# Additions of the mixes moved from GpSimd to VectorE, matmuls with unread results added, and calls reordered, in a fused attention and RWKV layer

## The chip, the cores and the metric

The kernel runs on one core of a Trainium2 chip, in float32. The metric is the device time of one execution in microseconds; lower is better. Runs are compared by their median.

## What is computed

Eight batches of 256 rows by 512 columns go through two layers. Cut to what matters (L0 is attention without a softmax, L1 an RWKV-6 layer over the 256 rows, with 32 heads of 16 channels):

```python
# L0
theta_x, phi_x, g_x = conv1x1(theta, x).T, conv1x1(phi, x_2), conv1x1(g, x_2).T
W = jnp.einsum('bnc,bcm->bnm', theta_x, phi_x) / phi_x.shape[-1]
x = batch_norm(conv1x1(w, W @ g_x)) + x
# L1
xa = _ln(x, ln1_w, ln1_b)
sx = jnp.concatenate([state[:, i0 + 1][:, None], xa[:, :-1]], axis=1) - xa
t = jnp.tanh((xa + sx * maa_x) @ maa_w1).reshape(B, L, 5, -1)
mw, mk, mv, mr, mg = einsum('blfd,fdc->blfc', t, maa_w2)
xw = xa + sx * (maa_w + mw)        # and xk, xv, xr, xg: the five mixes
w = jnp.exp(-jnp.exp(time_decay + jnp.tanh(xw @ decay_w1) @ decay_w2))
r, k, v, g = xr @ Wr.T, xk @ Wk.T, xv @ Wv.T, silu(xg @ Wg.T)
# per step: a = k v^T; out = r (faaaa * a + s); s = a + w * s
x = x + head_norm(outs) * g @ Wo.T
xc = _ln(x, ln2_w, ln2_b)          # then two more mixes with the row before
x = x + sigmoid(xr2 @ fWr.T) * (square(relu(xk2 @ fWk.T)) @ fWv.T)
```

## The kernel before

Every engine has its own program of named pieces, and an `iteration(i)` written out by hand (L607 to 658 TensorE, L923 to 960 ScalarE, L1317 to 1364 VectorE, L1440 to 1454 GpSimd, L282 to 288 the DMA queue) sets their order. A piece takes a batch number: `b0` is batch i, `b1` batch i-1 and so on, so that one iteration holds the front of one batch, the middle of the one before and the tail of the one before that. The `a_` pieces are L0, the first norm, the mixes and the five projections; the `b_` pieces are the recurrence; the `c_` pieces are the output projection, the second norm and the last three projections. The queues are strict: a piece that waits holds up all that is behind it on its engine.

**The mixes.** `a_mix(a, step)` runs five times per batch, in the order w, k, v, r, g. TensorE writes m into PSUM (L394), VectorE computes (m + maa) * sx, four instructions of 128x256, into `xmix` (L1045), and GpSimd adds xa to it in place, two instructions of 128x512 (L1393). The semaphore `mix_scaled` counts halves that VectorE has done, `mix_ready` the halves that GpSimd has done. TensorE's `a_decay` waits for the first mix, `a_key`, `a_value`, `a_receptance` and `a_gate` for the second to the fifth; `xmix` has three slots for the five.

**The recurrence** is cut into blocks and done in 17 chunks of 128x512. Of each, a product is made (`b_prod`: the first three on VectorE, L1069 and L1075, the 14 others on GpSimd, L1403), TensorE sums it over heads with a matmul (L483), and VectorE weighs it with v (`b_weigh`, L1137) and reduces it (L1143), with an addition to `yint` at the end of a level (L1148). There are three buffers of products and two PSUM banks. Between levels R and K are scaled (`b_update_r` on VectorE L1107, `b_update_k` on GpSimd L1415) by products of the decays (`b_wprod`, L1092). Then come the sums over blocks (`b_sums`), a scan (`b_scan`) and the reads of the states (`b_reads`).

**The tail.** `b_normed` (L1209, L1213) writes y over the tile that `c_value` of the batch before reads, and so waits for its `fv_mm`. `c_gate` is L1223, `c_x2` L1230 to 1234, `c_rstd` on GpSimd L1383 and L1385, `c_z` L1242, `c_shift` L1251 and L1255, `c_shift_r` L1264. TensorE's `c_key` (L401 into PC) waits for the last instruction of L1255. `c_out` is L1274 and L1276.

**GpSimd's order.** A mix of batch i-2 or i-3 stands between the chunks of batch i-4 in its queue: `a_mix(b2, 0)` ahead of the next batch's first chunk, `a_mix(b3, 1)` behind chunk 6, `a_mix(b3, 2)` behind chunk 14. `c_rstd` stands behind chunks 2 and 6.

Of the kernel before, what the change touches and what calls it, by code (L numbers as in the profile page):

```python
# [10 lines left out]
P = 128  # L11
# [10 lines left out]
def build_xattn_rwkv(nc, x_d, ctx_d, shift_d, s0_d, chan_d, bnv_d, theta_b_d, pgb_d, thetaT_d, pgT_d, ww_d,  # L22
# [23 lines left out]
    LAGS = 5  # L46

    with ExitStack() as ctx:
# [191 lines left out]
        def _(sp):  # L240
# [41 lines left out]
            def iteration(i):  # L282
                b0, b1, b3, b4 = (batch(i, n) for n in [0, 1, 3, 4])
                load_x(b1)
                store(b4)
                load_ctx(b0)
                bring_x1(b3)
                keep_x1(b1)
# [6 lines left out]
        def _(pe):  # L295
            def a_phi_g(s):
                if s is None:
                    return
                pe.wait_ge(ctx_in, 16 * (s + 1))
# [60 lines left out]
            def a_turn(s):  # L360
                if s is None:
                    return
                pe.wait_ge(z1_ready, s + 1)
# [47 lines left out]
            def a_decay(a):  # L411
                if a is None:
                    return
                pe.wait_ge(mix_ready, 10 * a + 2)
# [86 lines left out]
            def b_sums(u, t):  # L501
                if u is None:
                    return
                pe.wait_ge(vrow_ready, 4 * (u + 1))
# [14 lines left out]
            def b_reads(u, t):  # L519
# [5 lines left out]
                for ct in range(CT):  # L525
                    pe.matmul(CH[:, t * C + ct * P:t * C + (ct + 1) * P], yint[:, ct * L + t * P:ct * L + (t + 1) * P],
                              ident[:], start=(ct == 0), stop=False, is_transpose=True, skip_group_check=True)
                pe.wait_ge(st_ready, 4 * (TT * u + t + 1))
# [18 lines left out]
            def c_turn_y(c, t):  # L547
                if c is None:
                    return
                pe.wait_ge(yn_ready, TT * c + t + 1)  # L550
# [4 lines left out]
            def c_wo(c, t):  # L555
                if c is None:
                    return
                pe.wait_ge(yg_ready, TT * c + t + 1)
# [7 lines left out]
            def c_turn(c, t):  # L566
                if c is None:
                    return
                pe.wait_ge(z2_ready, TT * c + t + 1)
                turn_rows_half(sqb, t, PC, z2_turned)  # L570

            def c_key(c, half):
                if c is None:
                    return
                pe.wait_ge(xk2_ready, c + 1)
# [31 lines left out]
            def iteration(i):  # L607
                b0, b1, b2, b3, b4 = (batch(i, n) for n in [0, 1, 2, 3, 4])
                a_receptance(b2, 1)
                a_att(b1)  # L610
# [6 lines left out]
                c_value(b4, 0)  # L617
                a_gate(b2, 0)
                a_turn(b1)
                a_gate(b2, 1)  # L620
# [12 lines left out]
                a_mix(b1, 1)  # L633
                b_chunks(b2, 5, 7)
                a_decay2(b1)
                b_chunks(b2, 7, 8)
                a_mix(b1, 2)
                b_chunks(b2, 8, 9)
                a_key(b1, 0)
                b_chunks(b2, 9, 11)  # L640
                c_turn(b3, 0)
# [866 lines left out]
```

## Time and profile before

| | |
|---|---|
| three runs | 983.77 us median (978.49 to 983.92) |
| the profiled execution | 985.67 us, its span 983.9 us |
| TensorE busy | 879.4 us (89%) |
| VectorE busy | 649.8 us (66%) |
| ScalarE busy | 353.4 us (36%) |
| GpSimd busy | 309.6 us (31%) |
| mean granted TensorE clock | 0.954 |

Busy shares are means over the whole span. A piece of the pipeline is bound by one engine or another, so the profile is read stage by stage. A duration is from the start of an instruction to its end; consecutive instructions of an engine overlap a little, which is why starts lie a little closer than the durations.

### The profile page before, as it was taken

What the parts mean: (1) busy time and instruction counts of PE and PEld (TensorE: products, weight loads), DVE (VectorE), ACT (ScalarE), POOL (GpSimd) and SP (SyncE); (2) the same over time, 40 slices, a digit from 0 to 9 for tenths busy, and PEclk for the clock granted to TensorE, in tenths of its full rate; (3) what the DMA queues carried; (4) which work ended last, traced back from release to release, by engine and by line L of the source; (5) the groups of instructions that cost most, each with busy time, mean ns of one, the idle gap of its engine ahead of it and who ended that gap; (6) DMA issues with size and microseconds to landing.
All of it is one profiled execution on the core that took longest, in us unless ns stands there. A gap on an engine that the chain in (4) does not pass through costs nothing.

```text
span 983.9 us, 16101 instructions
## 1 busy us (share of the span) xinstructions
PE 879.4 (89%) x6370; PEld 574.4 (58%) x6370; DVE 649.8 (66%) x1109; ACT 353.4 (36%) x714; POOL 309.6 (31%) x281
## 2 busy tenths in 40 slices
PE   5499689989999899989999899989999899876958
PEld 3277358736865477635866477635865476524534
DVE  3523793799548974599557974699548974695451
ACT  0221213732446223632445324532445226312621
POOL 2121471066102830057101830067102830170000
PEclk8679899999999999999999999999999999988889
DMA  9501000200003000030003000030001000100010
GB/s 314 219 1 50 16 0 4 85 1 1 1 1 107 1 1 2 1 107 1 2 1 88 20 1 2 2 107 1 2 1 65 1 1 2 44 0 2 2 43 22
DMA packets 16587, 32.50 MB, mean 33 GB/s; under 512 B 2176, under 2 KB 3840, under 8 KB 16512
## 3 DMA queue, kind: packets, MB, share of 16 engines
q1 hardware_dynamic: 13888, 29.89, 9.2%
q10 hardware_dynamic: 2624, 1.58, 0.5%
q8 instruction: 51, 0.84, 0.3%
q14 instruction: 24, 0.20, 0.1%
HBM read 23.08 MB, written 8.39 MB: 32 GB/s over the span
## 4 chain that ended last, share of the span: by engine, by line
PE 64%; DVE 21%; issue 8%; ACT 4%; POOL 2%; DMA 0%; DVEq 0%; ACTq 0%; POOLq 0%
PE PB L401 20%; PE PC L407 11%; PE PC L401 6%; DVE av L1137 4%; PE CH L483 4%; PE PA L394 3%; PE CH L536 3%; PE PA L306 3%; DVE wprod L1092 3%; PE CH L516 3%; DVE xmix L1045 2%; PE PA L344 2%; DVE y L1223 2%; PE CH L356 1%; PE PB L375 1%
## 5 line engine op out<-in xcount | busy, mean ns | idle before, releaser
L1393 POOL TENSOR_TENSOR xmix<-xmix,xa 128x512 f32<-128x512 f32 x80 | 96.8, 1231 | 339.2 <-DVE xmix L1045 339.2
L483 PE MATMUL CH<-prod,ones 128*128 128x512 f32 x272 | 148.0, 644 | 27.9 <-POOL prod L1403 22.6
L1403 POOL TENSOR_TENSOR prod<-RA,K 128x512 f32<-128x512 f32 x112 | 138.7, 1261 | 29.8 <-DVE RA L1107 14.7
L483 PEld LDWEIGHTS CH<-prod,ones 128*128 128x128 f32 x272 | 45.6, 195 | 93.3 <-POOL prod L1403 57.8
L1045 DVE SCALAR_TENSOR_TENSOR xmix<-PA,chan,sx 128x256 f32<-128x256 f32 x160 | 66.2, 476 | 45.3 <-PE PA L394 45.3
L845 ACT ACTIVATE st<-av,half 32x512 f32<-32x512 f32 x64 | 74.5, 1164 | 30.7 <-DVE av L1182 29.2
L1137 DVE TENSOR_TENSOR av<-CH,vT 128x512 f32<-128x512 f32 x112 | 76.3, 681 | 8.6 <-PE CH L483 8.4
L1143 DVE TENSOR_REDUCE yred<-av 128x64 f32<-128x512 f32 (+2 forms) x112 | 76.9, 686 | 3.9
L1173 DVE SCALAR_TENSOR_TENSOR av<-CH,half,av 128x128 f32<-128x128 f32 (+1 forms) x64 | 17.5, 337 | 84.0 <-ACT av L833 84.0
L401 PE MATMUL PC<-sqb,sq_fWk 128*128 128x256 f32 x256 | 63.2, 404 | 9.5 <-DVE sqb L1255 9.5
L401 PEld LDWEIGHTS PC<-sqb,sq_fWk 128*128 128x128 f32 x256 | 51.2, 203 | 23.1 <-DVE sqb L1255 12.4
L562 PE MATMUL PC<-sq_Wo,y 128*128 128x512 f32 x128 | 58.1, 598 | 4.7 <-DVE y L1223 4.7
L401 PE MATMUL PB<-xmix,sq_Wv 128*128 128x256 f32 x256 | 59.9, 388 | 0.0
L401 PE MATMUL PB<-xmix,sq_Wk 128*128 128x256 f32 x256 | 59.5, 387 | 0.0
L407 PE MATMUL PC<-sq_fWr,sxc 128*128 128x512 f32 x128 | 59.5, 613 | 0.0
L407 PE MATMUL PC<-sq_fWv,y 128*128 128x512 f32 x128 | 58.8, 603 | 0.0
L401 PE MATMUL PB<-xmix,sq_Wr 128*128 128x256 f32 x256 | 58.8, 383 | 0.0
L401 PE MATMUL PB<-xmix,sq_Wg 128*128 128x256 f32 x256 | 57.8, 379 | 0.0
L401 PEld LDWEIGHTS PB<-xmix,sq_Wk 128*128 128x128 f32 x256 | 49.8, 195 | 13.7 <-issue 3.6
L401 PEld LDWEIGHTS PB<-xmix,sq_Wv 128*128 128x128 f32 x256 | 48.4, 194 | 9.2 <-issue 3.0
L401 PEld LDWEIGHTS PB<-xmix,sq_Wg 128*128 128x128 f32 x256 | 48.0, 190 | 9.4 <-issue 3.5
L738 ACT ACTIVATE K<-PB 128x512 f32<-128x512 f32 x16 | 8.8, 595 | 124.4 <-PE CH L356 116.8
(139 smaller groups left out, 1420.7 us busy)
## 6 DMA issues: line engine op xcount, KB each, us to landing
ctx_t<-in_ctx SPq DMA_DIRECT2D x8, 512.0 KB, 4.4
x<-in_x SPq DMA_DIRECT2D x8, 512.0 KB, 3.7
x_rows<-x SPq DMA_DIRECT2D x8, 512.0 KB, 4.9
x<-x_rows SPq DMA_DIRECT2D x8, 512.0 KB, 4.0
out_x<-x SPq DMA_DIRECT2D x8, 512.0 KB, 3.0
sq_Wk<-in_square SPq DMA_DIRECT2D x1, 1024.0 KB, 11.5
sq_Wv<-in_square SPq DMA_DIRECT2D x1, 1024.0 KB, 14.5
sq_Wr<-in_square SPq DMA_DIRECT2D x1, 1024.0 KB, 17.2
```

The source lines that it names most:

```text
L306: mm = pe.matmul(PA[:, m * 256:(m + 1) * 256], ctx_t[:, kt, m * P:(m + 1) * P], pgT[:, kt, :], start=(kt == 0), stop=(kt == TT - 1))
L394: mm = pe.matmul(PA[:, ct * L:(ct + 1) * L], w2[rows, MIX_COL[step][ct] * P:(MIX_COL[step][ct] + 1) * P], t[rows], start=True, stop=True)
L401: mm = pe.matmul(out[:, mt * L:(mt + 1) * L], w[:, kt, mt * P:(mt + 1) * P], rhs[:, kt, :], start=(kt == 0), stop=(kt == CT - 1))
L407: mm = pe.matmul(out[:, t * C:(t + 1) * C], lhs[:, kt, t * P:(t + 1) * P], w[:, kt, :], start=(kt == 0), stop=(kt == CT - 1))
L483: pe.matmul(CH[:, (g % 2) * CHUNK:(g % 2 + 1) * CHUNK], ones16[:], prod[:, g % 3, :], start=True, stop=True).then_inc(chunk_mm, 1)
L562: mm = pe.matmul(PC[:, t * C:(t + 1) * C], y[:, t * C + kt * P:t * C + (kt + 1) * P], sq_w["Wo"][:, kt, :], start=(kt == 0), stop=(kt == C ...
L845: act.activation(st[p, :, :, 32 * q:32 * q + S], src, ACT.Copy, scale=half[p, 0:1]).then_inc(st_ready, 1)
L1045: i = dve.scalar_tensor_tensor(xmix[:, SLOT_OF[name], ct, :], PA[:, ct * L:(ct + 1) * L], vec("maa_" + name, ct), sx[:, ct, :], ALU.add, A ...
L1137: dve.tensor_tensor(by_pair(dst, h), by_pair(src, h), v, ALU.mult).then_inc(av_ready, 1)
L1143: dve.tensor_reduce(yred[:, c * n:(c + 1) * n], by_pair(dst, h), AX.X, ALU.add).then_inc(red_ready, 1)
L1393: pool.tensor_tensor(m, m, xa[:, ct:ct + 2, 1:L + 1], ALU.add).then_inc(mix_ready, 1)
L1403: pool.tensor_tensor(by_pair(prod[:, g % 3, :], h), r, k, ALU.mult).then_inc(prod_pool, 1)
```

## The change

- **Mixes.** The two additions of every mix leave GpSimd and stand on VectorE, each behind a wait for its half of the scaling. VectorE now raises `mix_ready`.
- **Matmuls with unread results.** `keep_warm(bank, n)` issues n matmuls of 128x256 on the zeroed tile `dec` into a PSUM bank that nothing reads before it is written again. They stand ahead of waits: for batch 0 in `a_phi_g` (6), `a_turn` (9), `a_ranks` (13) and `a_decay` (8), and for the last batch in `b_sums` (4, twice), `b_reads` (8, twice), `c_turn_y` (5), `c_wo` (7), `c_turn` (9) and `c_key` (11).
- **Order.** One iteration less: pieces at the head of an iteration now stand at the end of the one before, which changes nothing by itself. Moved in earnest are TensorE's `a_mix(b1, 3)`, now between chunks 14 and 15, the output turns and values among others, VectorE's `a_mix(b1, 0)` behind `b_wprod` and chunk 2, `c_gate` and `c_x2`, and on GpSimd `c_rstd` (behind chunks 6 and 7).

TensorE, VectorE and GpSimd, cut (ScalarE's `b_krow` moves ahead of `a_key`, `a_value` behind `c_relu`, all of `b_expand` ahead of `a_xa`; the DMA queue gets `load_x` ahead of `load_ctx`, and `store` at the end):

```diff
+            def keep_warm(bank, n):
+                for _ in range(n):
+                    pe.matmul(bank[:, 0:L], dec[:, 0:P], dec[:], start=True, stop=True)
...
             def a_ranks(a):
+                if a == 0:
+                    keep_warm(CH, 13)
                 pe.wait_ge(xxx_ready, CT * (a + 1))
...
             def c_key(c, half):
+                if c == B - 1 and half == 0:
+                    pe.wait_ge(gate_ready, 2 * B)
+                    keep_warm(PB, 11)
                 pe.wait_ge(xk2_ready, c + 1)
...
@@ TensorE, iteration @@
                 a_ranks(b1)
+                b_chunks(b2, 0, 1)
                 c_turn_y(b3, 0)
+                a_mix(b1, 0)
                 c_turn_y(b3, 1)
-                b_chunks(b2, 0, 1)
-                a_mix(b1, 0)
-                b_chunks(b2, 1, 3)
+                b_chunks(b2, 1, 5)
                 c_wo(b3, 0)
                 a_decay(b1)
-                b_chunks(b2, 3, 5)
+                a_mix(b1, 1)
+                b_chunks(b2, 5, 6)
                 c_wo(b3, 1)
...
                 a_key(b1, 1)
                 c_key(b3, 0)
-                b_chunks(b2, 14, 17)
+                b_chunks(b2, 14, 15)
+                a_mix(b1, 3)
+                b_chunks(b2, 15, 17)
                 c_key(b3, 1)
                 b_turn_k(b2)
-                a_mix(b1, 3)
+                b_turn_v(b2)
                 a_value(b1, 0)
-                b_turn_v(b2)
+                b_sums(b2, 0)
                 a_value(b1, 1)
+                b_sums(b2, 1)
                 a_mix(b1, 4)
-                b_sums(b2, 0)
                 a_receptance(b1, 0)
-                b_sums(b2, 1)
                 a_phi_g(b0)
...
@@ VectorE, a_mix @@
                     if ct % 2:
                         i.then_inc(mix_scaled, 1)
+                for ct in [0, 2]:
+                    dve.wait_ge(mix_scaled, 10 * a + 2 * step + ct // 2 + 1)
+                    m = xmix[:, SLOT_OF[name], ct:ct + 2]
+                    dve.tensor_tensor(m, m, xa[:, ct:ct + 2, 1:L + 1], ALU.add).then_inc(mix_ready, 1)
...
@@ VectorE, iteration @@
-                b_normed(b3, 0)
+                b_prod(b2, 0)
                 c_out(b4, 1)
-                b_normed(b3, 1)
-                b_prod(b2, 0)
                 b_prod(b2, 1)
-                b_chunks(b2, 0, 1)
+                b_chunks(b2, 0, 2)
+                c_gate(b3, 0)
+                b_chunks(b2, 2, 3)
                 a_mix(b1, 0)
-                c_gate(b3, 0)
-                b_chunks(b2, 1, 2)
+                b_chunks(b2, 3, 5)
                 c_gate(b3, 1)
-                b_chunks(b2, 2, 3)
+                a_mix(b1, 1)
                 c_x2(b3, 0)
-                b_chunks(b2, 3, 5)
+                b_chunks(b2, 5, 6)
                 c_x2(b3, 1)
...
                 b_chunks(b2, 12, 13)
                 a_mix(b1, 2)
                 b_chunks(b2, 13, 17)
-                a_mix(b1, 3)
                 c_shift_r(b3)
                 b_sums(b2, 0)
+                a_mix(b1, 3)
+                b_sums(b2, 1)
                 a_mix(b1, 4)
-                b_sums(b2, 1)
                 b_scan(b2)
...
@@ GpSimd, iteration @@
-                b_chunks(b4, 0, 3)
-                c_rstd(b5, 0)
-                b_chunks(b4, 3, 7)
-                c_rstd(b5, 1)
-                a_mix(b3, 1)
-                b_chunks(b4, 7, 15)
-                a_mix(b3, 2)
...
-                a_mix(b2, 0)
+                b_chunks(b3, 0, 7)
+                c_rstd(b4, 0)
+                b_chunks(b3, 7, 8)
+                c_rstd(b4, 1)
+                b_chunks(b3, 8, 11)
```

## Rows read from the trace of the kernel before

**Rows 1.** The page, part 2: TensorE clock granted, tenths in 40 slices.

```profile
PEclk8679899999999999999999999999999999988889
```

**Rows 2.** Windows: start:end, us, then busy (count) by engine, clock, DMA share, GB/s.

```profile
417.30:461.40 44.10, 38.94 (x165) 20.79 (x163) 42.73 (x65) 13.99 (x40) 29.19 (x25) 1.00 0.19 60
...
461.40:527.80 66.40, 66.38 (x634) 48.63 (x634) 37.92 (x73) 29.78 (x50) 9.09 (x9) 1.00 0.01 1
...
638.20:748.60 110.40, 105.50 (x799) 69.60 (x798) 80.57 (x138) 43.69 (x89) 38.29 (x34) 1.00 0.08 25
```

**Rows 3.** Timeline of VectorE: start, us, instruction, count, [idle before, releaser].

```profile
417.44 0.69 DVE L1213 TENSOR_TENSOR y<-CH,hvar 128x512 f32<-128x512 f32 x1 [1.05 <-PE PC L407]
...
423.69 1.66 DVE L1045 SCALAR_TENSOR_TENSOR xmix<-PA,chan,sx 128x256 f32<-128x256 f32 x4 [0.46 <-PE PA L394]
...
459.02 2.36 DVE L1255 SCALAR_TENSOR_TENSOR sqb<-sxc,chan,xc 128x256 f32<-128x256 f32 x4
...
470.74 0.69 DVE L1148 TENSOR_TENSOR yint<-yint,yred 128x512 f32<-128x512 f32 x1
```

**Rows 4.** Timeline of TensorE around the end of that stage.

```profile
461.44 3.72 PE L401 MATMUL PC<-sqb,sq_fWk 128*128 128x256 f32 x16
465.00 2.99 PE L483 MATMUL CH<-prod,ones 128*128 128x512 f32 x6
...
472.25 1.13 PE L394 MATMUL PA<-tmix,maa_w 32*128 32x256 f32 x8
```

**Rows 5.** VectorE groups from 417.3 to 461.4 us: busy us, mean ns, idle before.

```profile
L1148 DVE TENSOR_TENSOR yint<-yint,yred 128x512 f32<-128x512 f32 x3 | 3.3, 1087 | 0.1
L1223 DVE TENSOR_TENSOR y<-y,gate 128x512 f32<-128x512 f32 x2 | 2.7, 1370 | 0.0
L1242 DVE TENSOR_SCALAR sqb<-x,mv,rstd 128x512 f32<-128x512 f32 x2 | 2.6, 1287 | 0.0
...
L1092 DVE TENSOR_TENSOR wprod<-wprod 128x256 f32<-128x256 f32 (+1 forms) x2 | 1.9, 946 | 0.1
```

**Rows 6.** VectorE groups from 922.5 to 982 us, GpSimd nearly idle.

```profile
L1223 DVE TENSOR_TENSOR y<-y,gate 128x512 f32<-128x512 f32 x2 | 1.4, 692 | 1.6 <-ACT y L866 1.6
...
L1242 DVE TENSOR_SCALAR sqb<-x,mv,rstd 128x512 f32<-128x512 f32 x2 | 1.1, 540 | 0.7 <-POOL rstd L1385 0.7
```

**Rows 7.** The additions among the GpSimd groups from 417.3 to 461.4 us.

```profile
L1393 POOL TENSOR_TENSOR xmix<-xmix,xa 128x512 f32<-128x512 f32 x4 | 5.1, 1292 | 23.7 <-DVE xmix L1045 23.7
```

**Rows 8.** VectorE's L1092 over the whole span: count, ns min/median/max, first and last start.

```profile
L1092 DVE TENSOR_TENSOR wprod<-W x8: 680/1752/1754, 110.7 to 856.5; 128x512 f32<-128x512 f32 x8
```

**Rows 9.** Timeline of VectorE, the same stage of the first and the last batch.

```profile
109.09 1.66 DVE L1045 SCALAR_TENSOR_TENSOR xmix<-PA,chan,sx 128x256 f32<-128x256 f32 x4 [1.84 <-PE PA L394]
...
111.71 2.87 DVE L1092 TENSOR_TENSOR wprod<-wprod 128x256 f32<-128x256 f32 x2
...
857.17 0.75 DVE L1092 TENSOR_TENSOR wprod<-wprod 128x256 f32<-128x256 f32 x2
```

**Rows 10.** Timeline of TensorE in the first 70 us, batch 0.

```profile
30.36 1.97 PE L350 MATMUL PA<-ident,zbuf 128*128 128x128 f32 x8 [4.48 <-DVE zbuf L1008]
36.25 3.75 PE L375 MATMUL PB<-zbuf,maa_w 128*128 128x256 f32 x8 [3.92 <-DVE zbuf L1026]
...
48.89 1.98 PE L417 MATMUL PB<-xmix,dec_w 128*64 128x128 f32 x16 [3.37 <-POOL xmix L1393]
...
65.63 1.13 PE L394 MATMUL PA<-tmix,maa_w 32*128 32x256 f32 x8
```

**Rows 11.** Windows in the first 200 us, columns as in rows 2.

```profile
43.30:60.30 17.00, 13.49 (x56) 9.15 (x57) 4.98 (x12) 3.80 (x10) 6.93 (x6) 0.50 0.00 1
...
145.70:152.50 6.80, 6.63 (x23) 4.93 (x24) 3.15 (x7) 2.07 (x4) 1.65 (x2) 0.50 0.01 2
```

**Rows 12.** Timeline of TensorE at the end.

```profile
909.90 2.59 PE L516 MATMUL CH<-vz,prod 32*32 32x64 f32 x128 [2.59 <-DVE av L1173]
...
955.29 10.20 PE L401 MATMUL PC<-sqb,sq_fWk 128*128 128x256 f32 x32 [4.80 <-DVE sqb L1255]
```

More of the change, by code:

```diff
@@ L282, in iteration @@
             def iteration(i):
-                b0, b1, b3, b4 = (batch(i, n) for n in [0, 1, 3, 4])
-                load_x(b1)
-                store(b4)
+                b0, b3 = (batch(i, n) for n in [0, 3])
+                load_x(b0)
                 load_ctx(b0)
                 bring_x1(b3)
-                keep_x1(b1)
+                keep_x1(b0)
+                store(b3)
             for i in range(B + LAGS):
@@ L298, in a_phi_g @@
                     return
+                if s == 0:
+                    pe.wait_ge(const_set, 3)
+                    keep_warm(CH, 6)
                 pe.wait_ge(ctx_in, 16 * (s + 1))
@@ L362, in a_turn @@
                     return
+                if s == 0:
+                    keep_warm(CH, 9)
                 pe.wait_ge(z1_ready, s + 1)
@@ L413, in a_decay @@
                     return
+                if a == 0:
+                    keep_warm(CH, 8)
                 pe.wait_ge(mix_ready, 10 * a + 2)
@@ L549, in c_turn_y @@
                     return
+                if c == B - 1 and t == 0:
+                    pe.wait_ge(gate_ready, 2 * B)
+                    keep_warm(PB, 5)
                 pe.wait_ge(yn_ready, TT * c + t + 1)
@@ L557, in c_wo @@
                     return
+                if c == B - 1 and t == 0:
+                    pe.wait_ge(gate_ready, 2 * B)
+                    keep_warm(PB, 7)
                 pe.wait_ge(yg_ready, TT * c + t + 1)
@@ L568, in c_turn @@
                     return
+                if c == B - 1 and t == 0:
+                    pe.wait_ge(gate_ready, 2 * B)
+                    keep_warm(PB, 9)
                 pe.wait_ge(z2_ready, TT * c + t + 1)
@@ L957, in iteration @@
                 b_expand(b2, 1, 0)
-                setup(b0)
                 b_expand(b2, 1, 1)
                 b_expand(b2, 1, 2)
+                b_expand(b2, 1, 3)
+                setup(b0)
+                a_xa(b0)
             for i in range(B + LAGS):
@@ L1359, in iteration @@
                 b_expand(b2, 1)
+                c_out(b3, 0)
                 a_shift(b0)
-                c_out(b3, 0)
+                b_norm(b2, 1)
                 a_gate(b1)
-                b_norm(b2, 1)
+                b_normed(b2, 0)
+                b_normed(b2, 1)
                 centre_values(b0)
@@ L1440, in iteration @@
             def iteration(i):
-                b2, b3, b4, b5 = (batch(i, n) for n in [2, 3, 4, 5])
-                b_chunks(b4, 0, 3)
-                c_rstd(b5, 0)
-                b_chunks(b4, 3, 7)
-                c_rstd(b5, 1)
-                a_mix(b3, 1)
-                b_chunks(b4, 7, 15)
-                a_mix(b3, 2)
-                b_chunks(b4, 15, 16)
-                a_mix(b3, 3)
-                a_mix(b3, 4)
-                b_chunks(b4, 16, 17)
-                a_rstd(b2)
-                a_mix(b2, 0)
+                b2, b3, b4 = (batch(i, n) for n in [2, 3, 4])
+                b_chunks(b4, 11, 16)
+                a_rstd(b2)
+                b_chunks(b4, 16, 17)
+                b_chunks(b3, 0, 7)
[3 more added lines that the diff above has]
+                b_chunks(b3, 8, 11)
             for i in range(B + LAGS):
```

64 lines of the change are left out of this document (29 added, 35 removed).

## The prediction

> **What bounds the kernel now.** I read the page's clock line first: the granted clock is full in the middle and low only in the first and last slices [rows 1]. Next the windows. In the middle an iteration takes 110.4 us, and TensorE is busy for 105.5 of it [rows 2]; the reader is to see that this share hides two stages. From 417.3 to 461.4 us VectorE is busy for 42.7 of 44.1 us and TensorE for 38.9; from 461.4 to 527.8 us TensorE is busy for all of 66.4 us and VectorE for 37.9 [rows 2]. Then the timelines, for the hand-overs. VectorE's stage begins at 417.4 with y, which waits for the output values of the batch before [rows 3], and ends with L1255 (459.02 + 2.36 = 461.4), which releases TensorE's `c_key` at 461.44 [rows 3, 4]. So the period is VectorE's stage plus TensorE's, and an edit counts by the stage in which it lies. Last the groups of VectorE's stage against the same groups where GpSimd does next to nothing: y times gate takes 1370 ns against 692, `c_z` 1287 against 540, the addition to `yint` 1087 against 690 [rows 3, 5, 6]. `c_z` and the instructions that read two tiles of SBUF wait there for what GpSimd is running.
>
> **The additions, in the middle.** Ten move per batch. On VectorE they have no row; the nearest is L1148, the same form, two tiles of 128x512 and in place: 0.69 us without GpSimd, 1.09 as a mean in the stage. The dear end is y times gate, 1.37 [rows 3, 5]. Four of the ten (mixes w and k) lie in VectorE's stage. I take the low end for them, because the code has GpSimd waiting at both places: beside mix w it has made products 3 and 4 and waits for R of the next level, which VectorE updates behind the mix; beside mix k it stands in `c_rstd`, which waits for `c_x2`, again behind the mix. Consecutive starts lie some 0.05 us closer than durations: 4 x 0.65 = +2.6 us (dear end 5.5).
>
> What comes back in this stage: (a) VectorE's wait for the mix matmul, 0.46 us [rows 3], is filled, as `b_wprod` and chunk 1 now stand ahead of it: -0.5. (b) GpSimd's update of K loses the two additions ahead of it, 2 x 1.29 us [rows 7]; it runs against the first `b_wprod` instruction alone and is then through. That one takes 1.75 us as a median and 0.68 undisturbed, the next two 1.9 us in sum against 0.75 [rows 5, 8, 9]. Of these 2.2 us I take 1.4 as gained, and give 0.3 back for `c_gate` and `yint`, which now meet products: -1.1. VectorE's stage: 2.6 - 0.5 - 1.1 = +1.0 us (bounds -1 and +4).
>
> TensorE's stage: the matmuls of mix r (1.1 us [rows 4]) now stand between chunks 14 and 15. The three chunks there took 2.99 us for six instructions [rows 4], and by the timeline some 1 us of it was the last one's wait for VectorE's weighing. The mix fills that wait, while the additions of mix v (2 x 0.65, behind L1255) push the weighing back. Against it `b_turn_v` directly behind `b_turn_k` waits for ScalarE to copy krow, an estimated 0.4 us. Net -0.4 us. The additions of mixes r and g lie under TensorE's full 66.4 us, in which VectorE has 28.5 us free [rows 2]; without that cover they'd cost 4 x 0.69. Per period +0.6 us. The full pair of stages is run six times: **+3.6 us**. GpSimd loses ten additions a batch (12.9 us) but bounds neither stage, so that alone is worth nothing.
>
> Of the DMA queue: `load_x` and `load_ctx`, 512 KB each, come ahead of `bring_x1`, and `store` behind `keep_x1`. `c_x2`, which waits for `bring_x1`, moves back on VectorE behind chunks 3 and 4 and two mixes (some 9 us), and the loads are due half a period later. Nothing; if the cover failed, the cost would be the transfers' few microseconds a period.
>
> **The first stage of batch 0** has no tail beside it, and VectorE has waits of its own: 1.84 us for the mix matmul; 2.87 us for two instructions of L1092, against 0.75 when GpSimd is out of the way [rows 9]; and by the timeline 1.2 us for product 3, which GpSimd makes late. Ahead of the mix, `b_wprod` fills the first, the earlier update of K frees the second and third: -5.2. Six additions cost +3.9: **-1.3 us**. Behind it the clock was half from 145.7 to 152.5 us with TensorE busy for 6.63 [rows 11], which costs up to 3.3 us. I can't tell whether this spell stays and take half: **-1.7 us**.
>
> **Matmuls with unread results, start.** Eight matmuls of that form took 3.75 us at 1.2 GHz [rows 10]; sixteen take 3.72 us at 2.4 GHz [rows 4]: 0.47 and 0.23 us each. The nine ahead of `a_turn` (2.1 to 4.2 us) fit into 4.48 us of waiting, the thirteen ahead of `a_ranks` (3.0 at full clock) into 3.92, the eight ahead of `a_decay` (1.9) into 3.37 [rows 10]. What they can give: from 43.3 to 60.3 us the clock was half, and TensorE busy for 13.5 [rows 11]. If the clock holds: turns 1.97 becomes 1.05 (-0.9), ranks 3.75 becomes 1.9 (-1.9), the first mix matmuls likewise (-0.9), and its additions follow the scaling a little sooner on VectorE (-0.4). From `a_decay` at 48.89 to mix r at 65.63 is 16.7 us [rows 10]; at full clock the matmuls need 4.5 + 7.2 us and 0.4 of waiting for tanh and the mixes shows: 12.1, -4.6. Sum **-8.7 us**. Bounds: all cold, the thirteen take 6.1 us and are 2.2 late (+2.2); at best half of 13.5 plus the 3.7 before it, and a wait more, -11. The six at the very start change nothing, as batch 0's first sum waits for weights that VectorE scales.
>
> **End.** The last `c_key` took 10.20 us for 32 matmuls, after 4.80 us without work [rows 12]; at full clock 2 x 3.6. The eleven ahead of it (2.6 us) fit into the wait: -3.0. The second sums took 2.59 us after a wait of 2.59 [rows 12]; at full clock some 1.7: -0.9. The eights ahead of the reads (1.9 us each) lie under ScalarE's expansion; without it they'd cost 3.8. The last chunk stage has no mixes, so `c_x2` waits some 0.7 us for `c_wo`, and a `c_key` that also ran at half clock there may give 1.3 back. **-4.5 us** (bounds 0 and -8).
>
> **Sum.** 3.6 - 1.3 - 1.7 - 8.7 - 4.5 = -12.6. For an execution like the profiled one 985.67 - 12.6 = 973.1 us; its time lies 1.9 above the median, from which it'd be 971.2. I say 972.
>
> **Rivals.**
> - *Full price on VectorE; ends slower than before.* Each of the four additions meets a product on GpSimd and waits it out. For it: in this stage the nine instructions of rows 5 ran long in every group, and GpSimd is busy for 29.2 of 44.1 us [rows 2]. Against: the two places where GpSimd waits. Price: 1.37 for 0.65 is +2.9 us a period, six times +17: 972 + 17 = 989 us; from 1.14 us an addition (+12) the kernel is no faster than before. The Trainium skill (SBUF — State Buffer, Who interferes with whom) has this as a rule: a VectorE instruction with two inputs in SBUF and a GpSimd instruction that reads SBUF shut each other out for a whole instruction. The trace agrees, with 692 against 1370 ns.
> - *The clock isn't held.* Start +0 instead of -8.7, the spell at 145.7 stays, end -1: 985.67 + 3.6 - 1.3 - 1 = 987, from the median 985 us. For it: TensorE ran work at the half clock for 13.5 us on end [rows 11], so having work isn't by itself enough at once. Against: the waits filled are the ones ahead of these spells.
> - *GpSimd's absence frees more.* Over clean durations the groups of rows 5 and the first `b_wprod` lose 1.2 + 1.4 + 1.5 + 1.2 + 1.1 = 6.4 us a stage. If 3 of them go instead of 1.1, six periods give -11: 961 us.
> - The change doing nothing at all is no rival: the additions move in any case.
>
> **How the numbers follow.** Forecast 0.50, full price 0.17, clock not held 0.20, more freed 0.13. Within 1% of 983.77 (974 to 994) is about what a measurement of this kernel can't tell from no change. The forecast splits into 0.44 faster and 0.06 same, full price into 0.05 same and 0.12 slower, the clock into 0.18 same and 0.02 slower, the last is all faster: 0.57, 0.29, 0.14. The range 958 to 988 leaves out the upper half of the full price (0.09) and the far ends of the last and of the sum (0.08).
>
> **What would show it.** A period of 111.0 us in the windows; 113 or more means full price, under 110 the last rival. The new group of 80 additions on VectorE at 0.69 to 0.8 us mean; over 1.0 is the rival. The first L1092 near 1.5, the next two near 0.75. Granted clock 1.0 from 30 to 100 us, batch 0's ranks under 2.2 us, its mix r at about 57 us. The last `c_key` in 7.2 us. L1264 at 0.48 us, worth nothing. The forecast is wrong above all if chunks wait for VectorE's moved mixes, or if TensorE's stage grows by over 1 us.

## The result, and the profile after

| | before | after |
| --- | --- | --- |
| median of the runs, us | 983.85 (978.49 to 984.38, 4 runs) | 997.11 (994.26 to 999.94, 4 runs) |
| ratio | | 1.0147, 95% interval 1.0102 to 1.0193 |
| profiled execution, us | 985.67, span 983.9 | 999.94, span 998.1 |
| mean granted clock of TensorE | 0.954 | 0.965 |

Slower by 13 us, where 12 us less was forecast. The last line of the table is the odd one: the clock is higher than before and the kernel is slower. The clock line of the page, the counterpart of [rows 1], shows where it rose, at the end and just behind the first slices:

```profile
PEclk7899899989899999999999999999999999898999
```

The windows of the changed kernel: a steady period, one period with a half-clock spell in it (a stretch in which the granted clock is at the lower of its two levels, 1.2 GHz), the two stages of the steady one, and the two stretches of [rows 11].

```profile
420.00:531.30 111.30, 104.53 (x798) 69.50 (x797) 83.50 (x147) 43.59 (x90) 25.02 (x24) 1.00 0.07 25
531.30:643.60 112.30, 105.84 (x797) 69.90 (x796) 83.54 (x147) 43.55 (x90) 24.59 (x24) 0.98 0.07 25
420.16:464.60 44.44, 38.02 (x165) 20.89 (x163) 43.55 (x69) 14.07 (x40) 24.13 (x22) 1.00 0.14 48
464.60:531.44 66.84, 66.48 (x633) 48.61 (x634) 39.94 (x79) 29.51 (x50) 0.89 (x2) 1.00 0.02 9
43.30:60.30 17.00, 16.30 (x90) 12.51 (x91) 8.58 (x18) 4.30 (x10) 0.00 (x0) 0.90 0.01 1
143.30:150.10 6.80, 6.46 (x89) 5.33 (x91) 1.38 (x2) 4.57 (x9) 0.00 (x0) 1.00 0.00 0
```

Against [rows 2] the steady period is 111.3 us for 110.4, and both stages are 0.3 to 0.4 us longer; against [rows 11] the granted clock of the two cold stretches is 0.90 and 1.00 for 0.50. So the middle came out nearly as forecast, and the clock at the start was held but for a rest. The loss must be in what was paid for the clock.

TensorE's timeline at the start, which answers to [rows 10]; L299 is the unread matmul:

```profile
26.58 4.22 PE L299 MATMUL CH<-dec 128*128 128x256 f32 x18
31.26 1.09 PE L358 MATMUL PA<-ident,zbuf 128*128 128x128 f32 x8 [0.46 <-DVE zbuf L1041]
32.19 5.78 PE L299 MATMUL CH<-dec 128*128 128x256 f32 x26
37.81 1.89 PE L387 MATMUL PB<-zbuf,maa_w 128*128 128x256 f32 x8
...
44.36 5.21 PE L299 MATMUL CH<-dec 128*128 128x256 f32 x16
49.49 1.09 PE L431 MATMUL PB<-xmix,dec_w 128*64 128x128 f32 x16
...
61.72 1.13 PE L406 MATMUL PA<-tmix,maa_w 32*128 32x256 f32 x8
```

**Here is the error.** The code calls the matmul 9, 13 and 8 times, and the trace has 18, 26 and 16 records. A float32 matmul call of this kernel leaves two records, each over the whole tile (a transpose leaves one: `L358` has eight for eight calls). Nine calls took 4.22 us here and 3.88 further down, that is 0.43 to 0.47 us a call at full clock. The prediction divided [rows 10]'s 3.75 us by the eight records of `L375`, whose loop makes four calls, and priced the unread calls at half of what they take. So the ranks begin at 37.81 us where they began at 36.25, and the decay at 49.49 for 48.89. Of both, 0.9 us is not the calls': this execution came to the turns later, at 31.26 for 30.36 us, and the nine calls ahead of them fitted, with 0.46 us of the wait left. From the turns on the ranks are 0.7 us late and the decay 0.3 us early. Only behind the decay does the full clock pay: from the decay to mix r 12.2 us for 16.7.

The chain that ended last, its final part (start, us, what), with what answers to [rows 12] in its last lines:

```profile
929.84 3.46 PE PB L299 x16
933.29 1.89 PE CH L556 x64
...
939.25 3.46 PE PB L299 x16
942.70 1.88 PE CH L556 x64
...
948.22 2.16 PE PB L299 x10
950.38 0.99 PE PC L563 x8
951.37 3.02 PE PB L299 x14
954.39 6.87 PE PC L588 x16
961.26 3.88 PE PB L299 x18
...
971.63 7.17 PE PC L413 x32
```

Five groups of unread matmuls stand on the chain, 3.46 + 3.46 + 2.16 + 3.02 + 3.88 = 16.0 us. The last `c_key` is down from 10.20 to 7.17 us, just as forecast; but from the second-last `c_key` to the end of the span it takes 98.8 us (899.3 to 998.1) where the kernel before took 94.6 (889.3 to 983.9): 6.3 us more between the two `c_key`s, 2.1 us less behind the last.

VectorE's and TensorE's timelines around the hand-over in the middle, for [rows 3] and [rows 4]:

```profile
432.89 1.65 DVE L1078 SCALAR_TENSOR_TENSOR xmix<-PA,chan,sx 128x256 f32<-128x256 f32 x4
...
461.31 3.29 DVE L1292 SCALAR_TENSOR_TENSOR sqb<-sxc,chan,xc 128x256 f32<-128x256 f32 x4
```

```profile
464.65 3.72 PE L413 MATMUL PC<-sqb,sq_fWk 128*128 128x256 f32 x16 [0.84 <-DVE sqb L1292]
468.20 1.02 PE L497 MATMUL CH<-prod,ones 128*128 128x512 f32 x2
469.16 1.13 PE L406 MATMUL PA<-tmix,maa_w 32*128 32x256 f32 x8
470.22 1.98 PE L497 MATMUL CH<-prod,ones 128*128 128x512 f32 x4
```

And GpSimd's timeline at that place, after and then before:

```profile
462.43 1.09 POOL L1443 TENSOR_TENSOR K<-K,wprod 128x512 f32<-128x512 f32 x1 [0.23 <-POOL prod L1431]
```

```profile
463.57 2.32 POOL L1393 TENSOR_TENSOR xmix<-xmix,xa 128x512 f32<-128x512 f32 x2 [3.65 <-DVE xmix L1045]
465.84 1.10 POOL L1415 TENSOR_TENSOR K<-K,wprod 128x512 f32<-128x512 f32 x1
```

The four instructions that end VectorE's stage (L1255 before, L1292 now) write the input of `c_key`; I call them `xk2`, by their semaphore. They took 2.36 us before and take 3.29. GpSimd's last scaling of K used to wait behind two additions of a mix, which wait for VectorE; without them it runs at 462.43, in the middle of `xk2`. The moved work was a brake that kept another instruction out of the way. The additions themselves, over the whole span (ns, minimum, median, maximum):

```profile
L1085 DVE TENSOR_TENSOR xmix<-xmix,xa x80: 673/684/1394, 46.0 to 828.4; 128x512 f32<-128x512 f32 x80
L1129 DVE TENSOR_TENSOR wprod<-W x8: 681/1700/1712, 103.2 to 863.7; 128x512 f32<-128x512 f32 x8
```

At a median of 0.68 us they hit the price that was taken; `b_wprod`'s first instruction stayed at 1.70 us, as in [rows 8], where 1.5 was forecast.

Last, a place on which the prediction has no term. VectorE's and TensorE's timelines in iteration 3, the first with a tail beside it:

```profile
187.65 0.69 DVE L1239 TENSOR_REDUCE hvar<-prod 128x32 f32<-128x512 f32 x1 [1.69 <-ACT prod L885]
188.25 1.27 DVE L1093 SCALAR_TENSOR_TENSOR gate<-gate,PB 128x512 f32<-128x512 f32 x2
```

```profile
189.67 2.69 PE L387 MATMUL PB<-zbuf,maa_w 128*128 128x256 f32 x8 [2.72 <-DVE gate L1093]
...
212.09 6.65 PE L588 MATMUL PC<-sq_Wo,y 128*128 128x512 f32 x8 [2.26 <-DVE y L1260]
```

TensorE's in the kernel before, where the ranks wait for nothing:

```profile
193.08 1.99 PE L375 MATMUL PB<-zbuf,maa_w 128*128 128x256 f32 x8
```

The gate now stands behind a reduction that waits for ScalarE, so the ranks wait 2.72 us, and later pieces ran at half clock (the matmuls of `c_wo` took 6.65 us here, 3.70 in the middle). The first matmuls of a batch, its `phi_g`, serve as a mark: batch 2's was 6.1 us earlier than in the kernel before (161.0 for 167.1), and batch 3's is 4.2 us later (270.1 for 265.9).

### The profile page after: what moved, and what is told of

It reads as the page before. It is cut to its first block, busy times and chain, and to the rows that moved or that the text cites. A ratio compares the mean times of both kernels' runs of the same rounds, so it can differ in the third digit from the quotient of the medians.

```text
span 998.1 us, 16470 instructions
## 1 busy us (share of the span) xinstructions
PE 910.6 (91%) x6554; PEld 605.7 (61%) x6554; DVE 680.4 (68%) x1190; ACT 352.3 (35%) x714; POOL 201.9 (20%) x201
## 4 chain that ended last, share of the span: by engine, by line
PE 64%; DVE 23%; issue 9%; ACT 2%; POOL 1%; DMA 0%; DVEq 0%; ACTq 0%; POOLq 0%
PE PB L413 18%; PE PC L419 11%; PE PC L413 6%; DVE av L1174 4%; PE CH L497 4%; PE CH L556 3%; PE CH L533 3%; PE PC L588 3%; PE PA L314 2%; PE PA L406 2%; DVE xmix L1078 2%; DVE sqb L1292 2%; PE PA L352 2%; PE PA L326 2%; PE PB L299 2%
## 5 line engine op out<-in xcount | busy, mean ns | idle before, releaser
L497 PE MATMUL CH<-prod,ones 128*128 128x512 f32 x272 | 150.4, 656 | 32.8 <-POOL prod L1431 17.4
L1431 POOL TENSOR_TENSOR prod<-RA,K 128x512 f32<-128x512 f32 x112 | 135.8, 1231 | 92.1 <-DVE RA L1144 64.5
L878 ACT ACTIVATE st<-av,half 32x512 f32<-32x512 f32 x64 | 74.6, 1165 | 49.5 <-DVE av L1219 48.1
L413 PE MATMUL PC<-sqb,sq_fWk 128*128 128x256 f32 x256 | 60.9, 393 | 10.3 <-DVE sqb L1292 10.3
L588 PE MATMUL PC<-sq_Wo,y 128*128 128x512 f32 x128 | 63.1, 640 | 3.0 <-DVE y L1260 3.0
L413 PE MATMUL PB<-xmix,sq_Wr 128*128 128x256 f32 x256 | 61.1, 394 | 0.0
L419 PE MATMUL PC<-sq_fWr,sxc 128*128 128x512 f32 x128 | 57.2, 593 | 0.0
L413 PEld LDWEIGHTS PB<-xmix,sq_Wr 128*128 128x128 f32 x256 | 49.8, 197 | 9.9 <-issue 3.0
L835 ACT ACTIVATE prod<-CH 128x512 f32<-128x512 f32 x16 | 8.7, 595 | 131.4 <-PE CH L364 131.4
## 6 DMA issues: line engine op xcount, KB each, us to landing
sq_Wk<-in_square SPq DMA_DIRECT2D x1, 1024.0 KB, 12.5
```

The source lines that it names most:

```text
L413: mm = pe.matmul(out[:, mt * L:(mt + 1) * L], w[:, kt, mt * P:(mt + 1) * P], rhs[:, kt, :], start=(kt == 0), stop=(kt == CT - 1))
L419: mm = pe.matmul(out[:, t * C:(t + 1) * C], lhs[:, kt, t * P:(t + 1) * P], w[:, kt, :], start=(kt == 0), stop=(kt == CT - 1))
L497: pe.matmul(CH[:, (g % 2) * CHUNK:(g % 2 + 1) * CHUNK], ones16[:], prod[:, g % 3, :], start=True, stop=True).then_inc(chunk_mm, 1)
L588: mm = pe.matmul(PC[:, t * C:(t + 1) * C], y[:, t * C + kt * P:t * C + (kt + 1) * P], sq_w["Wo"][:, kt, :], start=(kt == 0), stop=(kt == C ...
L878: act.activation(st[p, :, :, 32 * q:32 * q + S], src, ACT.Copy, scale=half[p, 0:1]).then_inc(st_ready, 1)
L1431: pool.tensor_tensor(by_pair(prod[:, g % 3, :], h), r, k, ALU.mult).then_inc(prod_pool, 1)
```

## The experiments

Theory A: the unread calls take twice their price, so that they lie on the chain at the end and take back a part of the start. Theory B: the additions on VectorE carry the loss. Theory C: the new order does. (The letters in the expectations are each expectation's own.) Twelve kernels were run in four sets, each with the kernel before beside it; I compare the ratios to it, since the sets have slightly different medians of before (985.85, 984.38, 984.56, 982.17 us). A profile is one execution; executions of one kernel differ by several us, in the number of half-clock spells and in the clock of the first 30 us: without any edit there, the first turns of batch 0 begin between 26.6 (e1) and 30.4 us (before). So the start is best measured from those turns to `phi_g` of batch 1: 48.1 us before, 48.3 to 49.8 without calls (e1, e4, e5), 42.0 to 43.3 with the full calls (e3, e8, e11, changed), 39.6 to 43.9 with half of them (e2, e6, e7, e9, e10, e12).

| run | order, additions | unread calls | ratio (95% interval) |
| --- | --- | --- | --- |
| changed kernel | new, VectorE | start and end | 1.0147 (1.0102 to 1.0193) |
| e1 | new, VectorE | none | 1.0070 (1.0042 to 1.0097) |
| e2 | new, VectorE | half, start and end | 1.0032 (1.0002 to 1.0061) |
| e3 | old, GpSimd | start and end | 0.9988 (0.9965 to 1.0010) |
| e4 | old, VectorE | none | 1.0061 (1.0042 to 1.0079) |
| e5 | e1, K behind `xk2` | none | 1.0063 (1.0043 to 1.0084) |
| e6 | old, GpSimd | half, start | 0.9908 (0.9873 to 0.9944) |
| e7 | old, GpSimd | half, start; 8 at last `c_key` | 0.9905 (0.9878 to 0.9932) |
| e8 | new, VectorE | start | 1.0090 (1.0064 to 1.0115) |
| e9 | old, VectorE, K behind `xk2` | half, start | 0.9924 (0.9907 to 0.9941) |
| e10 | new, VectorE, K behind `xk2` | half, start | 0.9997 (0.9966 to 1.0027) |
| e11 | old, GpSimd | start | 0.9959 (0.9935 to 0.9983) |
| e12 | e10, gate first | half, start | 0.9966 (0.9953 to 0.9979) |

**e1, without any unread call.**

```
-                if s == 0:
-                    keep_warm(CH, 9)      # and the nine other places
```

> The changed kernel without any of the matmuls with unread results; mixes and order as changed. It splits the loss of 13 us into the unread matmuls on one side and mixes and order on the other. Theory A (the unread matmuls are twice as long as I priced them, 0.47 us a call at full clock, and stand in the chain at the end): the start gets slower by about 4 us (batch 1's first matmuls on ctx at 78 us in place of 74.5, as before the change), the stretch from the second-last c_key (899.3 us) to the end gets shorter than its 94.7 us, to 90 to 92; in sum 995 to 999 us. Rival B (all of the loss comes from the unread matmuls): 984 us or less. Rival C (the unread matmuls help as meant, and the loss is all in mixes and order): 1003 to 1010 us.

992.92 us, under the 995 to 999 expected, ratio 1.0070: about half of the loss goes with the calls. Their absence costs at the start (49.8 us from the turns to `phi_g` for 43.2; in absolute time only 76.4 for 74.5, since this execution reached the turns 4.7 us sooner) and gains at the end: 97.0 us from the second-last `c_key` on for 98.8 (the expectation's 94.7 ends with VectorE's last instruction, 4.1 us ahead of the span's end). That is less than I had expected, as the last `c_key` is cold again (9.9 us). The period is 111.2 us, so the calls have no part in it.

**e2, half the calls everywhere** (3, 4, 6, 4 and 2, 4, 2, 3, 4, 5).

```
-                    keep_warm(CH, 13)
+                    keep_warm(CH, 6)
```

> The changed kernel with half as many unread matmuls at each place (3, 4, 6, 4 at the start, 2, 4, 2, 3, 4, 5 at the end), which is the length that the prediction thought it had. Theory A: they now fit into the waits, ranks of batch 0 start near 35 us in place of 37.8, the stretch from the second-last c_key to the end falls from 94.7 to 88 to 91 us; 988 to 993 us. Rival B: 975 us. Rival C: 997 us or more, since half as many hold the clock less.

986.33 us, ratio 1.0032, better than expected. Against the changed kernel this is 11.5 in a thousand, with intervals well apart: halving the calls, and nothing else, gives some 11 us back. By the medians half is also better than none, but there the intervals overlap. Its start on TensorE:

```profile
33.02 2.75 PE L299 MATMUL CH<-dec 128*128 128x256 f32 x12
37.11 1.99 PE L387 MATMUL PB<-zbuf,maa_w 128*128 128x256 f32 x8 [1.33 <-DVE zbuf L1059]
...
46.64 1.09 PE L431 MATMUL PB<-xmix,dec_w 128*64 128x128 f32 x16 [1.04 <-DVE xmix L1085]
```

Six calls take what the prediction gave to thirteen, 2.75 for 3.0 us, and 1.33 and 1.04 us of the two waits are left. From the turns to batch 1's `phi_g` it is 39.6 us for 48.1, so -8.5 where -8.7 was forecast. From the second-last `c_key` on this profile (an execution of 996.09 us) takes 95.9 us for 98.8.

**e3, the unread calls alone**, and **e4, the additions alone**, both in the kernel before with its own order.

```
+            def keep_warm(bank, n): ...   # e3: all ten groups, and dec zeroed; no other edit
```

> The kernel before with the unread matmuls alone, at the same places and in the same number; mixes stay on GpSimd, order as before. Theory A: the start gains about 4 us, the end loses 2 to 4: 981 to 986 us. Rival B: 995 us or more. Rival C: 970 to 977 us.

```
+                for ct in [0, 2]:         # e4: behind VectorE's scaling
...
+                    dve.tensor_tensor(m, m, xa[:, ct:ct + 2, 1:L + 1], ALU.add)...
-                a_mix(b3, 1)              # and GpSimd's other mixes
```

> The kernel before with the additions of the mixes on VectorE alone; order as before, no unread matmuls. Theory A, with the price of 0.65 us an addition: VectorE's stage grows by 2.6 us less what GpSimd's calm gives back (1 us), six times, so +9: 990 to 995 us. If the additions met GpSimd's products and waited them out (rival full price, 1.37 us each) the stage would grow by 4 us or more: 1005 us or more. If GpSimd's calm gave all back: 980 to 984 us.

e3 took 985.48 us (ratio 0.9988) and e4 991.2 (1.0061). In e3 `phi_g` of batch 1 is 6.2 us early (72.2 us), the period stays 110.1, and between the last two `c_key`s there are 72.2 us for 66.0, of which 3.1 come back behind the last one: the end takes about half of what the start gives in this profile, and the ratio can't be told from 1. In e4 the period is 111.2 us in the old order as well, and `xk2` takes 3.28 us (a window of one period, then VectorE's timeline):

```profile
641.10:752.30 111.20, 105.30 (x798) 69.39 (x797) 82.92 (x147) 43.91 (x90) 24.95 (x24) 1.00 0.08 25
```

```profile
459.18 3.28 DVE L1259 SCALAR_TENSOR_TENSOR sqb<-sxc,chan,xc 128x256 f32<-128x256 f32 x4
```

So A holds for the calls, and B has a share of its own, about 1 us a period. C can't be the cause of the period.

**e5, is it the collision at `xk2`?** e1, with GpSimd's last scaling of K held back.

```
                     if nxt == N_CHUNKS:
+                        if u:
+                            pool.wait_ge(xk2_ready, u)
                         b_update_k(u, 8)
```

> The changed kernel without any unread matmul (e1_no_unread), and GpSimd's last addition to K waits until VectorE has written xk2, so it no longer runs against it. In e1_no_unread and in the changed kernel the writing of xk2 took 3.3 us where the kernel before took 2.4, and the period is 111.3 instead of 110.1. Theory (this collision is the main part of what the moved additions cost a period): xk2 back to 2.4 us or less, period 110.4, time 5 to 7 us below e1_no_unread's 992.9, that is 986 to 988. Rival (the four additions' own duration sets the period, the collision is hidden or moves to the next instruction that reads two tiles): period stays at 111.0 to 111.3, time 991 to 994.

The timeline of VectorE, then of GpSimd, then a window of one period:

```profile
457.34 2.36 DVE L1265 SCALAR_TENSOR_TENSOR sqb<-sxc,chan,xc 128x256 f32<-128x256 f32 x4
```

```profile
459.77 1.10 POOL L1416 TENSOR_TENSOR K<-K,wprod 128x512 f32<-128x512 f32 x1 [1.55 <-DVE sqb L1265]
```

```profile
416.00:526.40 110.40, 104.44 (x798) 69.48 (x797) 82.57 (x147) 43.62 (x90) 25.05 (x24) 1.00 0.07 25
```

`xk2` is back at 2.36 us and the period at 110.4: the collision is what the period lost. The time hardly followed: 990.79 us, ratio 1.0063 for e1's 1.0070, which is within the intervals, where 5 us less were expected. By the profiles the second-last `c_key` is 6.7 us earlier (890.7 for 897.4) and 1.7 of it goes again behind it; the medians show less than the two profiles do, and why stays open. e9 tests the same edit in the old order.

**e6, half the calls, at the start alone, in the kernel before; e7 adds eight ahead of the last `c_key`.**

```
+                if a == 0:                                # e6: 3, 4, 6, 4 calls
+                    keep_warm(CH, 6)
+                if c == B - 1 and half == 0:              # e7 has this too
+                    pe.wait_ge(gate_ready, 2 * B)
+                    keep_warm(PB, 8)
```

> The kernel before with unread matmuls at the start alone, and half as many calls as the change has (3, 4, 6, 4). Theory (a call costs 0.47 us at full clock, so half the calls fill the waits, and what is gained at the start stays): batch 1's first matmuls of phi_g 6 to 7 us earlier (at 72 instead of 78.4), all later stages as in the kernel before, time 6 us below it, 979 to 980. Rival (the early start is given back at the end whatever is done there, as seen where all unread matmuls were added to the kernel before and 6.2 us at the start left 1 to 2): 983 to 985.

> e6_half_start with eight more unread calls ahead of the last batch's key matmuls (3.8 us at full clock, 7.5 at half), which in the kernel before follow 4.80 us without work and take 10.20 us. Theory A (they fit the wait and bring the clock back): key matmuls 7.2 to 8.7 us, time 2 to 3 us below e6, 976 to 978. Theory B (they run at half clock themselves and overrun the wait by 2.7 us, the key matmuls then at full clock): no change against e6 within 1 us.

e6 took 974.03 us (ratio 0.9908): 9 us, 3 more than expected (interval 3.6 to 12.5). Its start on TensorE:

```profile
31.21 4.90 PE L298 MATMUL CH<-dec 128*128 128x256 f32 x12
35.94 1.89 PE L386 MATMUL PB<-zbuf,maa_w 128*128 128x256 f32 x8
...
42.33 3.67 PE L298 MATMUL CH<-dec 128*128 128x256 f32 x8
45.94 1.09 PE L430 MATMUL PB<-xmix,dec_w 128*64 128x128 f32 x16
...
58.56 1.13 PE L405 MATMUL PA<-tmix,maa_w 32*128 32x256 f32 x8
```

Part of the calls ran at half clock (six took 4.90 us). Yet the ranks are on time (35.94 for 36.25), the decay is 2.9 us early and mix r 7.1 us; 0.9 us of each stood already at the turns (29.45 for 30.36). e7 came to 974.36 us (0.9905), level with e6, where 2 to 3 us less were expected of calls that fit. At the last `c_key`:

```profile
937.96 3.62 PE L298 MATMUL PB<-dec 128*128 128x256 f32 x16
942.92 7.17 PE L412 MATMUL PC<-sqb,sq_fWk 128*128 128x256 f32 x32 [1.35 <-DVE sqb L1271]
```

The eight calls fit (1.35 us of the wait is left) and `c_key` takes 7.17 us; in e6 it took 8.57. A gain of 1.4 us in this profile, which the medians can't confirm. Both are faster than either kernel of the case.

**e8, the changed kernel without the groups at the end; e11, the kernel before with the start's groups in full.**

```
-                if c == B - 1 and half == 0:
-                    pe.wait_ge(gate_ready, 2 * B)
-                    keep_warm(PB, 11)     # e8: and the five other places
```

> The changed kernel without the six groups of unread matmuls at the end; the four groups at the start kept in full. Theory (the unread matmuls at the end lie on the chain and cost more than the clock they hold gives back): 3 to 6 us below the changed kernel's 997, so 991 to 994, near e1_no_unread's 992.9. From the second-last key matmuls to the end 95 to 97 us against 98.8. Rival (the end's groups pay for themselves, the loss is at the start and in iteration 3): 997 or more.

> The kernel before with the four groups of unread calls at the start in full (6, 9, 13, 8), none at the end. e3_unread_only, with the six groups at the end as well, had a ratio of 0.9988; e6_half_start, with half the start's, 0.9908. Theory (the groups at the end cost 5 us or more net, the full counts at the start run over their waits by only 1 to 2 us): 975 to 977. Rival (the doubled counts at the start take back what they give, and the end is level): 982 to 985.

e8 took 993.66 us (1.0090), as expected; its profile, of a much faster execution (985.67 us), takes 93.9 us from the second-last `c_key` on. e11 took 981.2 (0.9959). Between the kernels without calls and these two lie the full calls at the start: they gain 0.4% in the old order (e11), and in the new one they gain nothing (e8 against e1's 1.0070, +0.2% with intervals that overlap), although in both the stretch from the turns to `phi_g` is 5 to 6.5 us shorter. Where the new order loses that again is not settled. The groups at the end cost 1.0147 - 1.0090 = 0.6%, 5.6 us, in the new order, and 0.9988 - 0.9959 = 0.3%, 2.9 us, in the old (e3 less e11). Both are differences of ratios whose intervals overlap; that both have this sign, and the chain above, are the evidence. In e8 the chain goes through the expansion to the second reads:

```profile
929.23 1.17 ACT st L860
930.44 1.96 PE CH L550 x64
```

ScalarE's expansion leads to the reads, as before the change; with the eights TensorE leads to them itself (939.25, 942.70 above). e11 lies between my two expectations. Its `phi_g` of batch 1 is as early as e6's (70.9 and 71.4 us), so the doubled counts don't overrun there by much, and yet it is 5 us slower than e6. By the profiles this comes later, in places where neither differs in its program: 4.7 us between `phi_g` of batches 1 and 2 (90.0 and 85.3, at a mean granted clock of 0.92 and 0.96), and 7.8 us behind that of batch 7 (279.4 and 271.6, at 0.92 and 0.96 again); in between e11 is the faster by 2.7 us. Why the clock is lower there, stays open.

**e9 and e10: the additions and the order, with the other faults mended.** Both have e6's calls and e5's wait; e9 in the old order, e10 in the new.

```
-                    keep_warm(CH, 13)     # e10; e9 adds the same calls to e4
+                    keep_warm(CH, 6)      # both: 3, 4, 6, 4, no groups at the end
...
+                        if u:
+                            pool.wait_ge(xk2_ready, u)
```

> The kernel before in its own order, the additions on VectorE (as in e4_mixes_only, ratio 1.0061), GpSimd's last addition to K behind the writing of xk2, and half the unread calls at the start alone (3, 4, 6, 4; e6_half_start has a ratio of 0.9908 by them). Theory (a moved set of additions costs 1.1 us a period, of which the collision at xk2 is 0.9): writing xk2 2.4 us, period 110.4, time within 3 us of e6_half_start's 974, so 974 to 978. Rival (the additions cost 1 us a period in whatever way): period 111.2, 980 to 983.

> The changed kernel with its own order and additions, but half the unread calls at the start (3, 4, 6, 4), none at the end, and GpSimd's last addition to K behind the writing of xk2. Theory (the loss of the change is: calls twice as long as thought, calls on the chain at the end, the collision at xk2; and its order costs some us more in iteration 3 and at the end): against e5_k_update_late (990.8, no unread call) 6 to 9 us less, 982 to 985, level with the kernel before; still 7 to 9 us above e9_mixes_late_start, which is the price of the order. Rival (the order is free): level with e9_mixes_late_start, under 979.

e9 took 978.11 us (0.9924) and e10 984.99 (0.9997). The steady period of both is 110.2 to 110.4 us, here e9's:

```profile
516.80:627.00 110.20, 105.11 (x797) 69.36 (x796) 82.12 (x147) 43.80 (x90) 24.97 (x24) 1.00 0.08 25
```

With the collision mended the additions cost 0.9924 - 0.9908 = 0.16%, 1.6 us, instead of e4's 0.61%, 6.0 us; the intervals of e9 and e6 overlap, so that 1.6 is not told from nothing. And the order has a price of its own here, 0.9997 - 0.9924 = 0.73%, 7 us, though the steady period is the same: by the profiles 4.8 us between `phi_g` of batches 2 and 3 (103.8 for 99.0), 4.0 in the next period and 4.4 behind `phi_g` of batch 7 (277.6 for 273.2), against 3.5 gained between those of batches 1 and 2.

**e12, one step of the order undone:** the gate ahead of `b_norm` on VectorE, in e10.

```
                 c_out(b3, 0)
                 a_shift(b0)
-                b_norm(b2, 1)
                 a_gate(b1)
+                b_norm(b2, 1)
```

> e10_after_mended with one step of the order undone on VectorE: the gate ahead of the second b_norm, as in the kernel before. In e10 the third batch's ranks wait 2.72 us for the gate (186.19), which stands behind a reduction that waited 1.68 us for ScalarE's squares; half-clock spells and VectorE waits of 0.8 to 1.6 us follow, and iteration 3 takes 113.3 us between ranks against 111.3 in e9_mixes_late_start and 103.8 against 99.0 between phi_g's. Theory (this wait is the order's price in iteration 3): the wait at the third ranks under 1 us, ranks 1.5 to 2.5 us earlier, the granted clock there full, time 2 to 4 us under e10, ratio 0.996 to 0.998. Rival (the order's price is elsewhere, at the end and in the later ranks-to-chunk wait for product 3): ranks earlier by under 2 us and the gain gone by the next period; ratio as e10's 0.9997 within 0.001.

979.72 us, ratio 0.9966, 0.3% under e10, by intervals that just overlap. The ranks of iteration 3, in e10 and then in e12:

```profile
186.19 2.54 PE L387 MATMUL PB<-zbuf,maa_w 128*128 128x256 f32 x8 [2.72 <-DVE gate L1075]
```

```profile
181.70 1.97 PE L387 MATMUL PB<-zbuf,maa_w 128*128 128x256 f32 x8 [0.35 <-DVE gate L1075]
```

The wait has gone, and iteration 3 takes 99.8 us between `phi_g`s instead of 103.8. The wait of 2.72 us stands in all six profiles of the new order with the gate behind the norm (e1, e2, e5, e8, e10 and the changed kernel), and in none of the old order. So this one step is about 3 of the order's 7 us. The other 4 us (0.9966 - 0.9924) are not assigned; e10 and e12 have a period of 114.9 us behind iteration 3 where e9 has 110.9, and e12 too takes 277.8 us behind `phi_g` of batch 7.

## Why the prediction was wrong

**The step that failed is the price of an unread matmul**, "0.47 and 0.23 us each", from "eight matmuls took 3.75 us". These were eight records of four calls. A call takes 0.43 to 0.47 us at full clock and 0.94 at half. Halving the counts, which is to give them the length that they were thought to have, took 11 of the changed kernel's lost us away (e2). The same reading of records as calls stands in three terms.

- *Start, -8.7.* "The thirteen ahead of `a_ranks` (3.0 at full clock) into 3.92": they took 5.78, and from the turns on the ranks came 0.7 us late instead of 0.9 early. "The eight ahead of `a_decay` (1.9) into 3.37": 5.21, and the decay came 0.3 us early, where the sum needs it 4.1 early. The last piece, 12.1 us from the decay to mix r, was 12.2. Measured from the turns to batch 1's `phi_g`: -4.8 us (43.2 for 48.1); with half the calls, so with the durations I had meant, -8.5 (e2) and -6.2 (e6, whose calls ran in part at half clock).
- *End, -4.5.* "-3.0" at `c_key` came (7.17 us), and of the "-0.9" at the second sums 0.7 (1.88 us for 2.59). But the "eights ahead of the reads (1.9 us each) lie under ScalarE's expansion" were 3.46 us each on the chain, where its price "without it they'd cost 3.8" was itself half of the true one. The five groups make 16.0 us of chain, of which a part would have been waiting; net it is 4.2 us lost in the profile and 3 to 6 by the ratios (e3 and e11, the changed kernel and e8).
- *TensorE's stage, -0.4.* "Three chunks took 2.99 us for six instructions ... some 1 us of it was the last one's wait." Three calls at 0.94 us are 2.8: there was no such wait. Mix r filled nothing: its 1.13 us and the chunks' 1.02 and 1.98 us follow one another from 468.20 to 472.04, and the stage is 66.8 us for 66.4.

**VectorE's stage, +1.0 forecast, +0.3 measured** in the profiled period. The additions were right (0.68 us), the wait of 0.46 us was filled as forecast, `b_wprod` fell from 1.75 + 1.9 to 1.70 + 0.76 us (-1.2), and y times gate took 1.43 and 0.68 us instead of twice 1.37 (-0.6). `xk2` was missed: the text has GpSimd "then through", yet its last scaling of K now falls into `xk2`, +0.93 us. It is the mechanism of the rival of the full price, looked for at the additions. The Trainium skill (SBUF — State Buffer, Who interferes with whom) has the rule that such pairs shut each other out; here the traces agree with it where I didn't apply it, since `xk2` takes 3.29 us with K's scaling beside it and 2.36 without.

**Period: 111.0 forecast, 111.3 measured, 110.4 without the collision (e5).** The sum was near, by errors of opposite sign. Six periods cost some 6 us (e4: +6.0), where 3.6 were priced.

**First stage of batch 0 and the spell behind it, -1.3 and -1.7.** From `phi_g` of batch 1 to batch 2 it is 86.5 us for 88.6, -2.1, and the clock in the window at 143.3 us is 1.00. The additions alone gave nothing there (89.1 in e4); the new order did (86.4 in e1).

**Iteration 3 had no term.** I costed the order by the full periods alone, in which the value matmuls of a tail (416.48, 3.70 us) stand ahead of the ranks and cover the gate; the first iteration with a norm has none. Measured 10.3 us in this profile: 109.2 us between the two `phi_g`s for 98.9. The same interval is 103.4 and 103.8 in e1 and e10, so some 4.7 us are the order's, of which e12 took 4.0 back; the rest are half-clock spells of this execution.

The rival that ended on the other side, full price on VectorE at 989 us, was wrong as well in its place, with additions of 0.68 us.

By the ratios the loss of 14.7 in a thousand adds up over single edits, each made to the kernel before it: +6.1 for the additions with their collision (e4), +0.9 for the order (e1 against e4), +2.0 for the start's calls (e8 against e1), +5.7 for the end's (the changed kernel against e8). The forecast had some +0.6 us for the first two together, -8.7 and -4.5 us for the calls. The last three steps are differences of ratios whose intervals overlap, and they are not fixed prices: the same start's calls gave -4.1 in the old order (e11), and the order cost 7.3 where the calls were half and the collision was gone (e10 against e9). So the calls and the order work against each other, and why is not settled.

## What to carry to other kernels

Divide a row's time by the calls that the code makes, not by the records that the trace counts, before you price a filler with it; then place fillers only where the wait is longer than they are at half clock, and not on the chain that ends last. When work leaves an engine, look at what comes next in its queue and where that will now run: the waits of the removed work may have kept two instructions apart. A new order has to be read in the first and last iterations too, since covers that hide a wait in the middle are missing there.

## What the runs showed of the hardware

- A float32 matmul call left two records: 9 calls gave 18, 13 gave 26. A call of 128x128 by 128x256 took 0.43 to 0.47 us at full clock (9 calls 3.88 us at 961.26, 4.22 at 26.58) and 0.94 at half (4 calls 3.75 us).
- An instruction of the scalar_tensor_tensor form with two tiles of SBUF is held up by GpSimd's tensor_tensor just as a tensor_tensor is: four took 1.67 us with GpSimd at rest (953.56 us, before), 2.36 with the end of a product beside them, 3.29 with that and K's scaling.
- A higher mean clock isn't a shorter time: 0.965 with 998.1 us of span against 0.954 with 983.9. And one step of the program is followed by half-clock spells in some periods and not in others of the same execution (111.3 and 112.3 us above), so a single profile can be several us off the median: e8's profiled execution took 985.67 us at a median of 993.66.
